# Dense experts' second products in 16-bit parts, and the first mixer's value rows in float32r

### What does this kernel compute?

```python
    # mixer of layer 0: 16 heads of 8
    x = x + y                                   # y: depthwise taps, then a 128x128 product
    qkv = jnp.einsum('btd,ed->bte', x, w_qkv).reshape(Bv, Tv, 3, H, Dh)
    q, k, v = (qkv[:, :, 0], qkv[:, :, 1], qkv[:, :, 2])
    ...
    kv = k_phi[..., :, None] * v[..., None, :]
    kv_prefix = jnp.cumsum(kv, axis=1)
    k_prefix = jnp.cumsum(k_phi, axis=1)
    num = jnp.einsum('bthd,bthdm->bthm', q_phi, kv_prefix)
    denom = jnp.sum(q_phi * k_prefix, axis=-1, keepdims=True)
    ...
    # dense experts of layer 0: 4 experts, hidden width 512
    gw = jax.nn.softmax(jnp.einsum('btd,ed->bte', h, w_moe_gate), axis=-1)
    hid = jax.nn.silu(jnp.einsum('btd,efd->btef', h, w1) + b1)
    eo = jnp.einsum('btef,edf->bted', hid, w2) + b2
    ffn = jnp.einsum('bte,bted->btd', gw, eo)
```

### What was edited?

In the mixer, the values are projected once for a chunk (`("V", c)`, weights `wv`), split by ScalarE and VectorE into a float32r high part and a float32r low part, and repeated over the rows by two float32r products with a 0/1 matrix `spread` in place of one float32 product with `w_vrep`. GpSimd makes `spread` once by a copy. The identity products that turn tiles become transposes. Late in the mixer `w2` is bounded, scaled and split into float16 high and low parts. In the experts, ScalarE writes silu to `raw` and a scaled copy to `hid`; the high part of `hid` is the upper 16 bits of each float32 read as bfloat16, the low part a float16 difference made by GpSimd, or by VectorE for groups 8, 9, 12 and 13. Each float32 product of `second` becomes three 16-bit products. A group takes 8 ranking rows at most in place of 9. Some buffers are shared and the loads of `wq` and `wk` are put after the mixer.

```diff
@@ mixer0, tensor
-                wait_out(pe, ("Y", c))
+                if v == 0:
+                    pe.wait_ge(s_pad, 2)
+                if m == 0:
+                    wait_out(pe, ("V", c))
                 if v >= 2:
                     pe.wait_ge(s_vout[v % 2], v // 2)
-                pe.matmul(V[v % 2][:], w_vrep[:, m, :], x1T[:, span(c, 1)], start=True, stop=True).then_inc(s_vr, 1)
+                pe.matmul(V[v % 2][:], spread[:, m, :], v_high[:, c % 2, :], start=True, stop=False)
+                pe.matmul(V[v % 2][:], spread[:, m, :], v_low[:, c % 2, :], start=False, stop=True).then_inc(s_vr, 1)
...
+                elif m == 2:
+                    project(("V", c), 7, x1T[:, span(c, 1)])
...
-                        ins = pe.matmul(bank(("R", c))[:, at], inv_rep[:, at], ident[:], start=True, stop=True)
+                        ins = pe.transpose(bank(("R", c))[:, at], inv_rep[:, at], ident[:])
@@ mixer0, scalar and vector
+                elif m == 3:
+                    wait_sum(act, ("V", c))
+                    if c >= 2:
+                        act.wait_ge(s_vr, MD * (c - 1))
+                    act.activation(v_high[:, c % 2, :], bank(("V", c))[:], ACT.Copy).then_inc(s_vh, 1)
...
+                if m == 3:
+                    dve.wait_ge(s_vh, c + 1)
+                    out(("V", c), dve.tensor_tensor(v_low[:, c % 2, :], bank(("V", c))[:], v_high[:, c % 2, :], ALU.subtract))
@@ mixer0, scalar and gpsimd: w2 in parts
+            def w2_scaled(k):
+                act.wait_ge(s_ln, 4)
...
+                act.activation(vs[:, k % 2, :], w2_all[:, span(k)], ACT.Copy, scale=scales[:, 5:6]).then_inc(s_sqrt, 1)
...
+            for c in range(NC):
+                pool.wait_ge(s_sqrt, W2_SCALED[c])
+                pool.tensor_copy(w2_parts[:, c, 0, :], vs[:, c % 2, :]).then_inc(s_pad, 1)
+                pool.wait_ge(s_pad, 2 + 2 * c + 1)
+                pool.tensor_tensor(w2_parts[:, c, 1, :], vs[:, c % 2, :], w2_parts[:, c, 0, :], ALU.subtract).then_inc(s_pad, 1)
@@ mixer0, vector: bounds of w2
+            def later_bounds():
+
+                dve.wait_ge(s_later, LATER_LOADS)
+                dve.wait_ge(s_v, steps[0])
+                for k in range(NC):
+                    ins = dve.tensor_reduce(quarters[:, k:k + 1], w2_all[:, span(k)], AX_X, ALU.max, apply_absolute_value=True)
+                step(ins)
+                dve.tensor_reduce(parts[:, 0:1], quarters[:], AX_X, ALU.max)
+                dve.tensor_reduce(parts[:, 1:2], t0["b1"][:], AX_X, ALU.max, apply_absolute_value=True).then_inc(s_rd, 1)
...
@@ experts0
-        ROWS, ROWS2 = (1, 1, 2, 1), (1, 1, 1, 1)
+        ROWS, ROWS2 = (1, 1, 1, 1), (1, 1, 1, 1)
+        BY_VECTOR = (8, 9, 12, 13)
...
+        def low_half(engine, n, hb):
+            engine.wait_ge(s_hid, n * HB + hb + 1)
+            engine.tensor_tensor(hid_low[:, n % 2, hb, :], hid[:, n % 2, hb, :], hid_high[:, n % 2, hb, :, 1],
+                                 ALU.subtract).then_inc(s_hlow, 1)
@@ experts0, tensor
-                        pe.wait_ge(s_hid, k - 1)
+                        pe.wait_ge(s_raw, k - 1)
...
-                pe.wait_ge(s_hid, (n + 1) * HB)
+                pe.wait_ge(s_hlow, (n + 1) * HB)
                 if n >= 2:
                     pe.wait_ge(s_acc, n - 1)
                 for i in range(TPC):
+                    out, at = E[n % 2][:, i * P:(i + 1) * P], slice(i * P, (i + 1) * P)
                     for hb in range(HB):
-                        ins = pe.matmul(E[n % 2][:, i * P:(i + 1) * P], hid[:, n % 2, hb, i * P:(i + 1) * P],
-                                        w2[:, e * HB + hb, :], start=hb == 0, stop=hb == HB - 1)
+                        high, low = (w2_parts[:, e, k, hb, :] for k in range(2))
+                        pe.matmul(out, hid_high[:, n % 2, hb, at, 1], high, start=hb == 0, stop=False)
+                        pe.matmul(out, hid_high[:, n % 2, hb, at, 1], low, start=False, stop=False)
+                        ins = pe.matmul(out, hid_low[:, n % 2, hb, at], high, start=False, stop=hb == HB - 1)
@@ experts0, scalar
-                for hb in range(HB):
+                for hb in range(HB + 1):
                     k = n * HB + hb
-                    act.wait_ge(s_h, k + 1)
-                    if n >= 2:
+                    if hb < HB:
+                        act.wait_ge(s_h, k + 1)
+                        if k >= 2:
+                            act.wait_ge(s_hid, k - 1)
+                        act.activation(raw[:, k % 2, :], H[k % 2][:], ACT.Silu,
+                                       bias=b1[:, e * HB + hb:e * HB + hb + 1], scale=scales[:, 4:5]).then_inc(s_raw, 1)
+                    if hb == 1 and n >= 2:
                         act.wait_ge(s_e, n - 1)
-                    act.activation(hid[:, n % 2, hb, :], H[k % 2][:], ACT.Silu,
-                                   bias=b1[:, e * HB + hb:e * HB + hb + 1], scale=scales[:, 4:5]).then_inc(s_hid, 1)
+                    if hb > 0:
+                        act.wait_ge(s_raw, k)
+                        act.activation(hid[:, n % 2, hb - 1, :], raw[:, (k - 1) % 2, :], ACT.Copy,
+                                       scale=scales[:, 6:7]).then_inc(s_hid, 1)
@@ experts0, gpsimd
+            for n in range(2):
+                low_halves(n)
             pool.tensor_copy(y_tok[:], xn_tok[:]).then_inc(s_y, 1)
+            for n in range(2, 5):
+                low_halves(n)
             pool.wait_ge(s_fill, 16)
...
+            low_halves(5, (0, 1))
+            low_halves(6, (2, 3, 4))
+            low_halves(7, (5, 6, 7))
+            send(range(HALF, NT))
+            for n in (10, 11):
+                pool.wait_ge(s_hlow, n * HB)
+                low_halves(n)
             pool.wait_ge(s_st, 16 * XC)
             pool.wait_ge(s_y, 1)
             for i in range(NT):
                 pool.indirect_dma_start(y_tok[:, i, :], None, dram["ye_rows"], bass.IndirectOffsetOnAxis(slot[:, i:i + 1], 0),
                                         bounds_check=SLOT_ROWS - 1, oob_is_err=False).then_inc(s_ga, 16)
 
+            pool.wait_ge(s_hlow, 14 * HB)
+            low_halves(14)
```

More of the change, by code:

```diff
@@ L14 @@
 F16 = mybir.dt.float16
+F32R = mybir.dt.float32r
 ACT = mybir.ActivationFunctionType
@@ L37 @@
 W_TOP = 2.0 ** 15
+HID_TOP = 2.0 ** 22
 MH, MD = 16, 8
@@ L205, in mixer0 @@
         phi = sb("phi0", [P, 2, 2, CW])
-        delta = sb("delta0", [P, 2, CW])
-        gate = sb("gate0", [P, 2, CW])
+        delta, gate = (keep[n][:].rearrange("p (k w) -> p k w", k=2) for n in ("wk", "wpos"))
         vs = sb("vs0", [P, 2, CW])
@@ L307, in _ @@
                 sp.dma_start(dst[:], dram[src]).then_inc(s_w, 16)
-            for dst, src in ((cos, "cos0"), (sin, "sin0"), (w_vrep, "w_vrep"), (b_gate, "b_gate")):
-                sp.dma_start(dst[:], dram[src]).then_inc(s_table, 16)
+            for dst, src in ((cos, "cos0"), (sin, "sin0"), (z[:, 0:2, :], "spread0"), (b_gate, "b_gate")):
+                sp.dma_start(dst if src == "spread0" else dst[:], dram[src]).then_inc(s_table, 16)
             for name in FIRST_WEIGHTS:
@@ L312, in _ @@
             sp.dma_start(sel[:], dram["sel0"]).then_inc(s_rows, 16)
-            for name in ("wq", "wk", "wv", "bq"):
+            for name in ("wv", "bq"):
                 sp.dma_start(keep[name][:], dram[name]).then_inc(s_later, 16)
@@ L377, in finish @@
                         at, t = slice(i * P, (i + 1) * P), slice(1 + c * CW + i * P, 1 + c * CW + (i + 1) * P)
-                        pe.matmul(bank(("X", c))[:, at], x1T[:, t], ident[:], start=i == 0, stop=False, skip_group_check=True)
+                        pe.matmul(bank(("X", c))[:, at], x1T[:, t], ident[:], start=i == 0, stop=False, is_transpose=True,
+                                  skip_group_check=True)
                     wait_out(pe, ("O", c))
@@ L381, in finish @@
                         at = slice(i * P, (i + 1) * P)
-                        ins = pe.matmul(bank(("X", c))[:, at], og[:, at], ident[:], start=False, stop=True,
+                        ins = pe.matmul(bank(("X", c))[:, at], og[:, at], ident[:], start=False, stop=True, is_transpose=True,
                                         skip_group_check=True)
@@ L463, in beat @@
                     bounds_summed()
+                elif u == UNITS - 1:
+                    pe.wait_ge(s_rd, 2)
+                    pe.matmul(BOUND2, keep["ones"][:], parts[:, 0:2], start=True, stop=True).then_inc(s_rl, 1)
             at_beats(beat)
@@ L603, in _ @@
             pool.memset(xnT[:, 0:2], 0.0).then_inc(s_pad, 1)
+            pool.wait_ge(s_table, TABLES)
+            pool.tensor_copy(spread[:], z[:, 0:2, :].rearrange("p k (m j) -> p (k m) j", j=P)).then_inc(s_pad, 1)
+            pool.wait_ge(s_pad, 2)
             def beat(u, c, m, coming, going):
@@ L706, in bound_parts, with later_sums, later_scales @@
                 dve.tensor_scalar(parts[:, 0:2], parts[:, 0:2], H_UNIT, None, ALU.mult).then_inc(s_rd, 1)
```

(51 more changed lines are left out.)

76 lines of the change are left out of this document (45 added, 31 removed).

### Where does the old version spend its time?

One profiled execution on the slowest core, in us unless ns is written; L12 is line 12 of the kernel. 1 busy time (PEld: TensorE's weight loads), 2 busy tenths in 40 slices (PEclk: granted clock), 3 DMA queues, 4 the chain that ended last, 5 costly groups with the idle time before them and its releaser, 6 DMA issues.

```text
span 1172.9 us, 28972 instructions
## 1 busy us (share of the span) xinstructions
PE 1124.5 (96%) x10571; PEld 734.9 (63%) x10571; DVE 892.7 (76%) x2209; ACT 694.8 (59%) x1386; POOL 845.4 (72%) x1135
## 2 busy tenths in 40 slices
PE   5999999999979999999999999999999999999998
PEld 2444566687736666666666666665676666566665
DVE  6878778624776887887799789879878877977664
ACT  5354343356335666677566656666666666766665
POOL 1877332203434988988898898898889889888997
PEclk9999999999989999999999999999999999999999
DMA  9200010113034220302312031130213204023001
GB/s 333 123 1 0 1 46 19 53 47 102 17 71 86 74 47 11 83 11 47 76 27 46 20 83 26 22 87 16 46 33 70 46 3 90 11 46 69 15 2 37
DMA packets 74897, 60.02 MB, mean 51 GB/s; under 512 B 38978, under 2 KB 69314, under 8 KB 73668
## 3 DMA queue, kind: packets, MB, share of 16 engines
q1 hardware_dynamic: 73732, 56.08, 19.1%
q0 software_dynamic: 1024, 2.09, 0.6%
HBM read 19.76 MB, written 4.72 MB: 21 GB/s over the span
## 4 chain that ended last, share of the span: by engine, by line
PE 66%; POOL 2%; ACT 2%; DVE 1%; issue 1%; POOLq 0%; DVEq 0%
PE S L2096 10%; PE S L2097 10%; PE A L2086 9%; PE S L2098 9%; PE O L2111 7%; PE O L2113 4%; POOL plow L1811 2%; PE M L2046 2%; PE M L2047 2%; PE M L2048 2%; PE O L2118 2%; PE O L2116 2%; PE O L2119 2%; PE M L2063 1%; ACT prob L2341 1%
## 5 line engine op out<-in xcount | busy, mean ns | idle before, releaser
L1811 POOL TENSOR_TENSOR plow<-prob 128x512 f16<-128x512 f32 (+3 forms) x640 | 587.5, 930 | 83.5 <-ACT prob L2341 58.9
L2341 ACT ACTIVATE prob<-S,keep_sigma 128x512 f32<-128x512 f32 (+3 forms) x640 | 392.8, 622 | 236.5 <-PE S L2098 232.3
L2460 DVE CUSTOM_DVE_ANT_0 junk<-A,mask_rows,part 128x512 bf16<-128x512 f32 (+3 forms) x384 | 247.0, 643 | 62.4 <-PE A L2086 45.7
L2096 PE MATMUL S<-rows 97*128 97x512 f16 (+3 forms) x640 | 223.0, 348 | 4.0 <-ACT prob L2341 3.7
L2097 PE MATMUL S<-rows 96*128 96x512 f16 (+3 forms) x640 | 222.3, 347 | 0.0
L2086 PE MATMUL A<-rows 96*128 96x512 f16 (+3 forms) x640 | 221.0, 346 | 1.3 <-DVE part L2460 1.0
L2098 PE MATMUL S<-rows 96*128 96x512 f16 (+3 forms) x640 | 220.8, 345 | 0.0
L2111 PE MATMUL O<-V,prob 128*128 128x129 f16 x1494 | 195.1, 220 | 0.0
L2113 PE MATMUL O<-V,plow 128*128 128x65 f16 x1494 | 186.3, 193 | 0.0
L2457 DVE TENSOR_REDUCE part<-A 128x1 f32<-128x512 f32 x192 | 131.3, 684 | 45.8 <-PE A L2086 43.8
L2111 PEld LDWEIGHTS O<-V,prob 128*128 128x128 bf16 x1494 | 138.0, 97 | 22.9
(11 more groups left out here) (433 smaller groups left out, 2280.7 us busy)
## 6 DMA issues: line engine op xcount, KB each, us to landing
rows<-stage_rows SPq DMA_DIRECT2D x64, 256.0 KB, 3.4
V<-stage_v SPq DMA_DIRECT2D x16, 516.0 KB, 4.7
W<-in_W SPq DMA_DIRECT2D x2, 2048.0 KB, 13.2
shifted<-turned SPq DMA_DIRECT2D x32, 128.0 KB, 2.2
rows<-stage_pos SPq DMA_DIRECT2D x64, 64.0 KB, 3.0
w<-in_w SPq DMA_DIRECT2D x2, 1024.0 KB, 10.0
xe_rows<-zero SPq DMA_DIRECT2D x1, 1280.0 KB, 6.0
ye_rows<-xe SPq DMA_DIRECT2D x5, 256.0 KB, 3.0
```

The source lines that it names most:

```text
L1811: pool.tensor_tensor(plow[:, k % PB, 0:w], full, full.bitcast(BF16).rearrange("p (q e) -> p q e", e=2)[:, :, 1], ALU.subtract).then_inc(s_ ...
L2096: pe.matmul(out[:, 0:w], kh[0:KR, k0:k1], qh[0:KR, q0:q1], start=True, stop=False, skip_group_check=True)
L2341: act.activation(prob[:, k % PB, 0:w], S[k % 2][:, 0:w], ACT.Exp, scale=sigma[:, 2 * p + h:2 * p + h + 1]).then_inc(s_exp, 1)
L2460: dve.tensor_tensor_reduce(junk[:, g % 2, 0:w], A[g % 2][:, 0:w], add, -1.0, before, ALU.add, ALU.min, out).then_inc(s_max, 1)
```

### How long did it take before?

| | before |
|---|---|
| median of 3 runs | 1177.04 us |
| profiled execution, its own time | 1174.68 us |
| profiled execution, span | 1172.9 us |
| granted TensorE clock, mean | 0.992 |
| PE busy, share of the span | 1124.5 us, 96% |
| PEld busy | 734.9 us, 63% |
| DVE busy | 892.7 us, 76% |
| ACT busy | 694.8 us, 59% |
| POOL busy | 845.4 us, 72% |
| GpSimd's low half in layer 1 (`plow<-prob`, 128x512, float16 from float32) | 930 ns mean |
| ScalarE's `hid<-EH` (128x512 float32) | 775 ns mean, 64 of them |

### What happened to the run time?

The kernel now needs 0.6% more time.

The kernel after takes 1181.98 us (median of 6 runs, 1181.14 to 1184.3) beside 1175.82 us before (6 runs); the ratio is 1.006 with a 95% interval of 1.0044 to 1.0076, so it is about 7 us slower. The profiled execution has a span of 1181.0 us beside 1172.9.

What follows compares the result with a forecast made beforehand. TensorE was taken to bound both changed stages, with other engines close behind. Gains of 8 (mixer), 5 and 6 (experts) less 4 for w2 made 15 us, giving 1162 us, 1150 to 1175 in 8 cases of 10.

Steps and rivals of the forecast that it cites:

- Price of the products: Mixer: two float32r row products take 0.43 us against 0.86 for one float32; experts: second products 2.6 us a group against 3.57.
- the way named as the strongest to the other side: Mixer and projections: float32r keeps float32's pace, two row products cost 1.72 us, kernel about 1195 us; slower given 0.09.
- The mixer, minus 8 us: Mixer: TensorE saves 3.9 us a chunk, 15.6 in four; half counted, as VectorE gains a subtraction: minus 8 us.
- The experts' groups 0 to 7, minus 5 us: First eight expert groups: shorter second products save about 1 us a group, VectorE's ranking passes hold back part: minus 5 us.
- The experts' groups 8 to 15, minus 6 us: Other eight expert groups: ScalarE limits at 5.4 us a group, was 6.58, so about 0.8 us remains: minus 6 us.
- GpSimd's low halves fit, as it idles there.: Experts: GpSimd's low halves, about 1.0 to 1.2 us each, fit into its idle time; no cost in the sum.
- Bounds, scales and split of w2 between the mixer and the experts, plus 4 us: Between mixer and experts: w2's bounds and scales on VectorE, parts on GpSimd, added on the path, about 4 us.

### Why was the prediction wrong?

The forecast was 1162 us, 15 us faster; the kernel is 7 us slower. The main cause: the products got cheaper on TensorE by what others must now do for them, and that work stands in the way at moments when TensorE is not what the kernel waits for. With the new passes on GpSimd taken out (its low halves one column wide, its split of w2 replaced by memsets) the kernel fell from 1.006 of before to 0.9989, 8.3 us, with 2.0 us of the experiment's own memset still in it; with ScalarE's second pass alone taken out it fell to 1.0013, 5.5 us. With both taken out it fell to 0.9959, 11.9 us.

- *Price of the products.* Near. A pair of float32r row products takes 0.46 to 0.57 us where 0.43 was said, against 0.86 for the one float32 product before; a group's second products take 2.67 us where 2.6 was said, against 3.57. The spacing of 0.055 us of the 16-bit products also agrees with the 56 ns that the Trainium skill gives in "TensorE: Matmul & The Clock Gate", section "Wait — 56ns, not 53.3ns?". That float32r might run at float32's pace, the way named as the strongest to the other side, did not come.
- *The mixer, minus 8 us: half of 15.6 us that TensorE was to save.* Right in sign, too large: the mixer's half of the change alone took 0.9974 of the time before, 3.1 us less. TensorE's own saving was put too high: from 18 to 126 us, all four chunks, its busy time fell from 100.4 to 93.3 us, 7.1 us. And VectorE, which was said to gain a subtraction (2.7 us), also became slower in the passes that make phi (877 to 1092 ns, 1.7 us); from 40 to 120 us it is busy 72.1 of 80 us, where it was 66.6, and TensorE waits for it more.
- *The experts' groups 0 to 7, minus 5 us.* Right only from where the first result is added: from VectorE's add of group 0 to that of group 8 the time fell from 72.3 to 66.0 us. From the first product of the experts to the add of group 0 it rose from 16.7 to 21.3 us, which the sum did not hold at all, so the whole stretch gained 1.7 us. There a small VectorE pass for the gate weights waits for an exponential that now stands behind ScalarE's second passes; with these left out the stretch took 17.1 us. GpSimd has a part in it: with its low halves one column wide it took 18.5.
- *The experts' groups 8 to 15, minus 6 us.* Wrong, and one of the two steps that failed. ScalarE was named as the limit, with silu and a copy in 5.4 us a group; it needs 5.9. (The 0.8 us that were to remain of 6.58 are 1.2 by these numbers.) To the add of group 10 some 2 us were gained, and from there to the end of the experts 7.4 us were lost, 6.2 of them between the adds of groups 11 and 13, where the kernel took 24.5 us before and 30.7 after. ScalarE also prepares layer 1's weights there. Its second pass is one of two causes: with that pass alone left out the stretch took 29.4 us, with GpSimd's new passes alone taken out 28.6, with both taken out 24.5 as before.
- *"GpSimd's low halves fit, as it idles there."* Wrong, the step that failed most. They fit GpSimd's own time (1.04 us each, where 1.0 to 1.2 were said), and hold up VectorE: passes of 0.69 us took up to 2.27. The kernel before with 48 such subtractions added, whose results nothing uses, took 1.0023 of its time, 2.7 us more; in its trace 3.3 us were lost in the stretch where three VectorE passes were held for 3.3 us. The rows that priced GpSimd's work came from stretches where it had nothing to do beside those passes. The mixer of the kernel before did hold a sign of it: its eight phi passes take 0.66 to 1.29 us, and one of 1.16 us ends 0.55 us behind the GpSimd product that it was issued into.
- *Bounds, scales and split of w2 between the mixer and the experts, plus 4 us.* Near in size, 5.4 us (24.2 to 29.6), and wrong in kind: it was priced as work on the path, and without the split on GpSimd 1.1 us of it is left. The split held VectorE's six passes that make the routing rows for 2.7 us more than before, and TensorE waited 3.51 us for them, where it had waited 0.32. It then made its six fillers in 4.37 us in place of 2.74, at a granted clock of 0.57 from 140 to 144. In the kernel with narrow low halves the same wait, 3.52 us, was followed by fillers of 2.74 us, so that the wait caused the lower clock is not shown. By the times, the split of w2 on GpSimd costs 6.1 us of the kernel (1.0041 with narrow low halves, 0.9989 without the split too).

Open: how much of the 8.3 us is VectorE blocked and how much GpSimd's own length in the chain of the low halves, since the narrow passes take both away. The blocked time read in the trace is 8.1 us on VectorE (2.7 between mixer and experts, 1.74 at the gate weights, 3.7 in the four passes that form x1, the input of the next layer, for the first chunks); the idle subtractions show 2.7 us of it in the measured time with GpSimd's length in nobody's chain, and they leave out the stretch between mixer and experts. Open too is how far the gathered rows of the routed experts, which come by DMA, bound the stretch from add 10 to add 11: it took 35.1 us before, 36.3 after and 41.4 in the kernel with both kinds of passes taken out. The later start of the mixer, 1.7 us in the mean of the profiles, was not tried by itself.

### What carries over to other kernels?

When work is moved from TensorE to engines that idle, price the whole chain in each stretch: an engine with free time can still block another, or stand in front of a small pass that all wait for. List the VectorE passes that lie on the path, those with both inputs in SBUF first, and keep long GpSimd instructions away from them; in this kernel six short passes and four long ones were held for 6.4 us in all (2.7 and 3.7), where 256 shortened products left an estimated 3.7 us of gain. Taking one new cost out can show little while another still stands beside it, so take them out together once. A gain on the busiest engine counts only in the stretches where its neighbours have room.

### What was not expected of the hardware?

- A VectorE pass of 64 elements a row, 0.22 us, took 1.96 us because a GpSimd copy of 1.89 us had started 0.01 us earlier; a pass issued into a GpSimd instruction ended 0.1 to 0.55 us behind that instruction's end, whatever its own size.
- A VectorE pass that waits is not always served at the end of the GpSimd instruction it was issued into: with silu written straight to `hid`, one of 0.69 us took 4.34 us and ended 0.56 us behind a GpSimd product issued 1.89 us after it. With the idle subtractions one took 2.79 us in the same way.
- After a wait of 3.51 us on TensorE the granted clock was 0.57 for the next 4 us in one kernel. After the same wait of 3.52 us in another it stayed at 1.00 for 8 us and was 0.57 in the 4 us behind them.
